# Edge one-hots of a graph kernel: six chunks side by side in place of pairs of chunks

**Trace summary.** The page is one execution under the profiler, slowest core; times in us unless marked ns, Lnnn a source line. Parts: engine busy times, 40 slices in busy tenths (PEclk is TensorE's granted clock), DMA queues, the critical chain, the costliest instruction groups (busy, mean ns, idle before and its releaser), DMA issues. The chain is left out here.

```text
span 1829.6 us, 17949 instructions
## 1 busy us (share of the span) xinstructions
PE 1416.6 (77%) x6208; PEld 1089.0 (60%) x6209; DVE 855.4 (47%) x1178; ACT 353.5 (19%) x454; POOL 79.1 (4%) x76
## 2 busy tenths in 40 slices
PE   1888753588971499994897999979968999669618
PEld 0666542477751244442686788857747888569617
DVE  7787711787753022213552422212755444355485
ACT  2111114244330111211211211102002000021200
POOL 2000000111102100001000000000000000000000
PEclk9999875798985699997899999989988999879859
DMA  4000063222314645564762544327246333330002
GB/s 160 23 24 24 9 187 130 66 98 98 118 55 76 213 161 195 196 233 170 262 223 106 186 131 149 127 93 280 98 151 240 140 147 132 120 122 0 1 0 112
DMA packets 83404, 231.36 MB, mean 126 GB/s; under 512 B 8724, under 2 KB 35622, under 8 KB 76058
## 3 DMA queue, kind: packets, MB, share of 16 engines
q1 hardware_dynamic: 77226, 210.37, 32.7%
q0 software_dynamic: 3488, 11.54, 2.0%
q10 hardware_dynamic: 2640, 8.80, 1.2%
HBM read 155.30 MB, written 75.39 MB: 126 GB/s over the span
## 5 line engine op out<-in xcount | busy, mean ns | idle before, releaser
L166 PE MATMUL neighbour_ps_out<-w_sage,neighbour_feat_t 128*128 128x512 f32 x960 | 227.2, 398 | 18.5 <-DVE w_sage L149 16.0
L166 PE MATMUL aggregate_ps_own<-w_sage,aggregate_feat_t 128*128 128x512 f32 x960 | 221.7, 390 | 0.0
L166 PEld LDWEIGHTS neighbour_ps_out<-w_sage,neighbour_feat_t 128*128 128x128 f32 x960 | 183.7, 193 | 58.4 <-issue 15.9
L1637 PE MATMUL aggregate_ps_sum<-neighbours,aggregate_counts 128*128 128x512 f32 x800 | 189.0, 395 | 36.5 <-DVE aggregate_counts_rest L1580 36.5
L166 PEld LDWEIGHTS aggregate_ps_own<-w_sage,aggregate_feat_t 128*128 128x128 f32 x960 | 179.6, 188 | 36.8
L1637 PEld LDWEIGHTS aggregate_ps_sum<-neighbours,aggregate_counts 128*128 128x128 f32 x800 | 153.0, 192 | 69.5 <-DVE aggregate_counts_rest L1580 37.4
L166 PE MATMUL attend_ps_h<-hidden_split,attend_weights 128*128 128x512 f32 x600 | 154.5, 420 | 9.6 <-DVE attend_weights L731 9.6
L166 PEld LDWEIGHTS attend_ps_h<-hidden_split,attend_weights 128*128 128x128 f32 x600 | 121.0, 203 | 39.7 <-DVE attend_weights L731 10.0
L578 PE MATMUL hidden_ps_h<-w_gnn,hidden_normed_t 128*128 128x512 f32 x480 | 132.8, 422 | 0.0
L578 PEld LDWEIGHTS hidden_ps_h<-w_gnn,hidden_normed_t 128*128 128x128 f32 x480 | 91.4, 198 | 20.0
L1592 DVE TENSOR_TENSOR aggregate_work<-aggregate_work,aggregate_ps_own 128x1024 f32<-128x1024 f32 x20 | 24.4, 1221 | 151.7 <-PE aggregate_ps_own L166 151.7
(11 more groups left out here) (280 smaller groups left out, 1684.9 us busy)
## 6 DMA issues: line engine op xcount, KB each, us to landing
expert_w_t<-in_L_ffn_W SPq DMA_DIRECT2D x16, 2048.0 KB, 9.5
aggregate_feat_t<-nodes_t_dram SPq DMA_DIRECT2D x20, 1024.0 KB, 6.4
aggregate_counts_raw<-turned_dram SPq DMA_DIRECT2D x20, 640.0 KB, 3.9
nodes_t_dram<-neighbour_feat_t SPq DMA_DIRECT2D x10, 1024.0 KB
nodes_t_dram<-aggregate_out_t SPq DMA_DIRECT2D x10, 1024.0 KB, 8.4
neighbour_feat_t<-nodes_t_dram SPq DMA_DIRECT2D x10, 1024.0 KB, 4.8
aggregate_work<-in_L_gnn_W_self SPq DMA_DIRECT2D x16, 512.0 KB, 4.5
turned_dram<-graph_counts SPq DMA_DIRECT2D x10, 640.0 KB, 7.4
```

Of the source, the lines that this page charges most:

```text
L166: last = pe.matmul(out[:, a:b], left(l, k), right(r, k)[:, a:b], start=start and n == 0, stop=stop and n == 2)
L1637: last_mm = pe.matmul(ps_sum[:, a:a + HALF], left[:, j, :], nodes[:, j, r, a:a + HALF], start=start, stop=stop)
```

**Starting point.**

| | before |
|---|---|
| median of three runs, us | 1834.74 (1832.81 to 1837.08) |
| profiled execution's own time, us | 1831.59 |
| its span, us | 1829.6 |
| mean granted TensorE clock | 0.883 |
| TensorE matmuls busy | 1416.6 us, 77% |
| VectorE busy | 855.4 us, 47% |
| ScalarE busy | 353.5 us, 19% |

**Computes.**

```python
h = x @ W                                     # x after a layer norm
e = jnp.exp(-leaky_relu((h @ a_l)[src] + (h @ a_r)[dst], 0.1))
rowsum = segment_sum(e, src, num_segments=N)
h_prime = segment_sum(e[:, None] * h[dst], src, num_segments=N) / (rowsum[:, None] + EPS)
```

**Change tried.** A unit's one-hots lie as `[column, chunk]` with all six chunks of a column adjacent, in place of three blocks of `[column, 2]`. The table of keys is repeated six times per column in place of two. VectorE's operands have one dimension less, its output is one run, and TensorE reads the 128 and the 280 columns of a chunk with a step of six float16 values (12 bytes) in place of two (4 bytes). The number of elements and instructions stays the same, but for the table, which has 1680 columns in place of 560.

```diff
-    graph.key_id = kept("key_id", [P, T * SPAN, 2], F16)
+    graph.key_id = kept("key_id", [P, T * SPAN, CHUNKS], F16)
...
-            dve.tensor_copy(graph.key_id[:], col_i[:].unsqueeze(2).broadcast_to([P, T * SPAN, 2])).then_inc(s_const, 1)
+            dve.tensor_copy(graph.key_id[:], col_i[:].unsqueeze(2).broadcast_to([P, T * SPAN, CHUNKS])).then_inc(s_const, 1)
...
-        hot = sb("hot", [P, 2, CHUNKS // 2, P + T * SPAN, 2], F16)
+        hot = sb("hot", [P, 2, P + T * SPAN, CHUNKS], F16)
...
-                    shape = [P, CHUNKS // 2, width, 2]
-                    mine = of[:, u * CHUNKS:(u + 1) * CHUNKS].rearrange("p (q r) -> p q r", r=2).unsqueeze(2)
-                    dve.tensor_tensor(slot[:, :, first:first + width, :], graph.key_id[:, 0:width, :].unsqueeze(1).broadcast_to(shape),
-                                      mine.broadcast_to(shape), ALU.is_equal).then_inc(s_hot, 1)
+                    mine = of[:, u * CHUNKS:(u + 1) * CHUNKS].unsqueeze(1).broadcast_to([P, width, CHUNKS])
+                    dve.tensor_tensor(slot[:, first:first + width, :], graph.key_id[:, 0:width, :], mine, ALU.is_equal).then_inc(s_hot, 1)
...
-                    q, r = c // 2, c % 2
-                    last = pe.matmul(ps_count[:, u % 2, 0:T * SPAN], hot[:, u % 2, q, 0:P, r], hot[:, u % 2, q, P:P + T * SPAN, r],
+                    last = pe.matmul(ps_count[:, u % 2, 0:T * SPAN], hot[:, u % 2, 0:P, c], hot[:, u % 2, P:P + T * SPAN, c],
                                      start=c == 0, stop=c == CHUNKS - 1)
```

More of the change, by code:

```diff
@@ L333, in graph_hidden_phase @@
         deg_t = sb("deg_t", [P, T, 3])
-        blocks = hot[:].rearrange("p a b c d -> p (a b c d)").bitcast(F32)[:, 0:NP]
+        blocks = hot[:].rearrange("p a b c -> p (a b c)").bitcast(F32)[:, 0:NP]
         ps_turn = ps("ps_turn", [P, 2, HALF])
```

**After the run.** Run time went up by 3.3%.

The kernel became slower: 1895.16 us (1894.38 to 1896.53) against 1835.20 us (1832.81 to 1837.08), four runs each; the ratio is 1.0328, with a 95% interval of 1.0310 to 1.0346. The difference of the medians is 60.0 us.

What follows compares the result with a forecast made beforehand. The prediction took TensorE and VectorE to take turns on the path in the stage from 41 to 246 us. It summed 1834.7 + 0 (VectorE) + 0 (TensorE) + 0.6 (key table copy) = 1835.3 us, range 1832 to 1857.

Steps and rivals of the forecast that it cites:

- The step that failed: Count matmuls, stage from 41 to 246 us: TensorE keeps one start each 0.125 us at a 12-byte step, cost 0 us.
- The slower outcome that the prediction named: Count matmuls: 12-byte step slows each from 0.125 to 0.21 us, kernel about 1854 us; chance of slower 34%.
- The factor of 1.7: VectorE's far step, 2393 against 1481 ns for 1280 elements, per element without the fixed part, applied to TensorE's 12-byte step.
- 36 of the 54 units on the path: In the slower outcome, six matmuls add 0.5 us per unit, and 36 of 54 units lengthen the kernel.
- the waits of 0.67 and 2.42 us per row tile: Stage from 41 to 246 us: in two of a row tile's six units TensorE waits this long for VectorE.
- VectorE, gain 0: One-hot pairs, stage from 41 to 246 us: longer runs of six leave VectorE's durations the same, gain 0 us.
- The longer key table, +0.58 us: Ahead of the stage, VectorE's copy filling the key table grows from 560 to 1680 elements, costing 0.58 us more.
- The chance of 60% for a time within 0.2%: Whole kernel: 60% for a time within 0.2%, beside 6% for faster and 34% for slower.

**Why the prediction was wrong.**

**The step that failed: that TensorE's count matmuls keep their pace when their columns lie 12 bytes apart, at a cost of 0 us.** This is the main cause of the outcome. With the columns of its moving operand 12 bytes apart, a float16 matmul of 280 columns took 552 ns in place of 285, and a group of six went from 0.91 to 2.40 us; there are 54 such groups. With the new layout for the moving operand alone the kernel took 1898.61 us against 1837.32 (ratio 1.0336); with it for the stationary operand alone 1839.75 (ratio 1.0020), where the matmuls stayed at 288 ns.

**What sets the pace.** When the six matmuls of a unit read with different steps, they took 287, 347, 414, 551 and 672 ns at 4, 6, 8, 12 and 16 bytes; with 136 columns, 345 ns at 12 bytes and 423, 422, 427 and 425 ns at 16, 24, 32 and 36. An estimate from these figures: a fixed part of about 175 ns and 1.78 ns for each new 16 bytes touched comes within 12 ns of all of them from 8 bytes up. At 12 bytes, four columns touch three such pieces, so 280 x 0.75 x 1.78 = 374 ns, and with the fixed part 549. At 6 bytes it gives 362 ns, 15 too many. At 4 bytes a column's share is 1.78 / 4 = 0.445 ns, and the pace of 0.125 us for 280 columns is 0.446; one column a cycle at 2.4 GHz would be 0.417. So the old layout stood at the edge at which the fetches are hidden, or just past it; no run decides which. That the piece is 16 bytes is what the growth up to there, and none beyond, supports; how the hardware fetches it was not seen. The Trainium skill, page "SBUF — State Buffer", section "Specifications (TRN2)", gives SBUF 16-byte cachelines and asks for at least two hits per line for full bandwidth. These runs agree with the 16 bytes and differ on the two hits, and the measurement decides: at a step of 8 bytes, two columns to the line, the matmul already took 414 ns.

**The slower outcome that the prediction named was of the right kind, with too small a size.** It let the step of 12 bytes slow TensorE as a far step had seemed to slow VectorE, by 1.7 times: from 0.125 to 0.21 us a matmul, 0.5 us more for six, and a kernel of about 1854 us. The pace measured is 0.37 us, three times, and 1.49 us more for six. The factor of 1.7 was no measure for TensorE, whose reads are paced by 1.78 ns a piece in these runs. It was a weak one for VectorE too, for it compared a reduction with an addition, two operations that differ in more than their steps.

**How much of it lengthens the kernel was read nearly right.** That outcome put the extra time of 36 of the 54 units on the path and none of the other 18. With the measured 1.49 us this would be 54 us. But the waits of 0.67 and 2.42 us per row tile, behind which the other 18 units were to hide, can hide only their own length. TensorE was busy for 76.45 us more in the stage, its waits shrank by 18.05 us (31.7 to 13.7), and the rest, 58.4 us, lengthened the stage. The stages behind it, up to 562 us in the trace before, kept their length within 1 us.

**VectorE, gain 0: right.** Its one-hots took 1027 and 554 ns, 1026 and 553 before. Fewer dimensions and one long output run were worth nothing here, where pairs of values were adjacent already. The Trainium skill, page "VectorE: DVE Perf Modes", section "Mode 2×_1P — pack two bf16 into one 32-bit read", asks for 16-bit values at steps of one so that two fit a read. Both layouts give that, and the trace agrees: the slope between the two widths is 0.52 ns an element in both kernels, half of the about 1.04 ns of a 32-bit addition (1481 ns for 1280 elements, less the same 0.15 us fixed). A faster VectorE could have given the new kernel at most the 13.7 us that TensorE still waited in the stage. VectorE itself waited 91.4 us ahead of the split of the transposed rows, against 46.7 before.

**The longer key table, +0.58 us: right.** The copy that fills it grew from 0.44 to 1.03 us, and the first count started at 43.4 us in place of 42.8. So the sum is 76.45 - 18.05 + 0.6 = 59.0 us, and 60.0 were measured.

**What the profile before could have told.** The count at 4 bytes ran at nearly one column per cycle. That shows that this step costs little, and nothing about the next: a pace close to the engine's own limit hides how close the supply of the operand is to its limit. The chance of 60% for a time within 0.2% rested on no row in which TensorE read at a wider step.

**What to carry to other kernels.**

Lay out TensorE's moving operand first, and give VectorE what is left: in this kernel each step beyond 4 bytes was paid for in each matmul (float16, 280 columns: 0.125 us apart at 4 bytes, 0.37 at 12), while VectorE needed only pairs of adjacent 16-bit values. The stationary operand bore the wider step: with loads of 126 ns in place of 97 the matmuls took 288 ns in place of 285. Loads much longer than that were not tried. To find a matmul whose pace is not set by the granted clock, compare it at the two levels: six strided counts took 2.40 us at both, six in the old layout 0.91 and 1.56.

**What the runs showed of the hardware that was not expected.**

- The length of a float16 matmul depends on the bytes between its moving columns, gradually and from 6 bytes on, up to 16 (280 columns: 287, 347, 414, 551 and 672 ns at 4, 6, 8, 12 and 16 bytes), and no further (136 columns: 423 at 16, 425 at 36).
- A weight load's length grows as well, but less: 96, 97, 104, 113, 127 and 143 ns at steps of 2, 4, 6, 8, 12 and 16 bytes for 128 columns. A load beside a slow matmul is longer too: with the stationary columns at 4 bytes and the moving ones at 12 in every matmul, its median was 116 ns.
- With the moving columns 12 bytes apart the matmuls did not slow down with the granted clock: 2.40 us for six at 1.00 and at 0.50.
